# An audio tower in one launch: the first layer norm's offset moved into the feed-forward's biases

### What does this kernel compute?

```python
def _layer_norm(x, g, b):
    m = x.mean(-1, keepdims=True)
    v = ((x - m) ** 2).mean(-1, keepdims=True)
    return (x - m) / jnp.sqrt(v + EPS) * g + b
...
def _forward(x, l_in_w, l_in_b, l_out_w, l_out_b, ln1_g, ln1_b, ff_w1, ff_b1, ff_w2, ff_b2, ln2_g, ln2_b, m_in_w, m_in_b, m_out_w, m_out_b):
    B, L, D = x.shape
    amp = jnp.abs(jnp.fft.rfft(x, axis=1))
    feat = jax.lax.stop_gradient(jnp.concatenate([x[:, -1:, :], amp], axis=1))
    src = feat + _pos_encoding(feat.shape[1], D)[None]
    a = _mha(src, l_in_w, l_in_b, l_out_w, l_out_b)
    src = _layer_norm(src + a, ln1_g, ln1_b)
    ff = jax.nn.relu(src @ ff_w1.T + ff_b1) @ ff_w2.T + ff_b2
    src = _layer_norm(src + ff, ln2_g, ln2_b)
    out = _mha(src, m_in_w, m_in_b, m_out_w, m_out_b)
    tau = jnp.clip(jax.nn.softplus(out[:, -1:, :]) / DIV_BASE, 0.01, 1.0)
...
    w = powers / powers.sum(-1, keepdims=True)
    return jnp.einsum('bdk,blkd->bld', w, xw)
...
# h = _L0_tok_ref(x, ...), the function above; then
h = h + _L0_attn_ref(_layernorm(h, axis=-1), L0_attn_W_qkv, L0_attn_W_out, L0_attn_b_out)
h = h + _L0_ffn_ref(_layernorm(h, axis=-1), L0_ffn_Wg, L0_ffn_bg, L0_ffn_W1, L0_ffn_b1, L0_ffn_W2, L0_ffn_b2)
```

### What was edited?

VectorE's product of the first norm goes straight into enc[0], without the offset, and ScalarE's pass over it is gone (the second norm keeps its own). The offset is put back in two places: two one-column matmuls multiply ff1 by it, and the result is added to ffb1 (ffb1e); and it is added to ffb2 (ffb2e) for the residual sum. Both are worked out once, in out_bias. The order of calls changes in many places on three engines; shown are those of the first norm, of the feed-forward and of the experts. The hunks that are left out only change the order of calls, and the list of semaphores' names.

```diff
@@ -137,6 +137,7 @@
         amp = amp2
         VL = sb("VL", [P, 2, P])
         boe = sb("boe", [P, 1])
+        ffb1e, ffb2e = sb("ffb1e", [P, 2]), sb("ffb2e", [P, 1])
 
         vleft_in = shared("encoder", [P, PAIRS, 16, LEFT])
         Qs1 = shared("encoder", [P, 2 * HALF, GR, TOK])
...
@@ -444,18 +445,18 @@
                                      scale=-0.5).then_inc(S[f"rstd_ready{k}"], 1)
 
             def normalised(k, c):
-                h, cl = c // 2, c % 2
-                act.wait_ge(S[f"lnn_ready{k}"], c + 1)
-                nc.scalar.activation(enc[k][:, 2 * c:2 * c + 2, :], lnn[:, 2 * c:2 * c + 2, :], ACT.Identity,
-                                     bias=col[f"b{k + 1}"]).then_inc(S[f"enc_ready{k}"], 1)
+                act.wait_ge(S["lnn_ready1"], c + 1)
+                nc.scalar.activation(enc[1][:, 2 * c:2 * c + 2, :], lnn[:, 2 * c:2 * c + 2, :], ACT.Identity,
+                                     bias=col["b2"]).then_inc(S["enc_ready1"], 1)
 
             def relu_step(h, cl, k):
                 c = 2 * h + cl
+                act.wait_ge(S["boe_ready"], 1)
                 act.wait_ge(S["ff1_done"], 2 * c + k + 1)
                 if c >= 2:
                     act.wait_ge(S["ff2_done"], c - 1)
                 nc.scalar.activation(relu[:, c % 2, k, :, :], psum[:, OWN * h + 2:OWN * h + 4, 0:2 * TOK], ACT.Relu,
-                                     bias=col["ffb1"][:, k:k + 1]).then_inc(S["relu_ready"], 1)
+                                     bias=ffb1e[:, k:k + 1]).then_inc(S["relu_ready"], 1)
 
             def tau_query(h):
                 act.wait_ge(S["s2t_done"], h + 1)
...
@@ -606,27 +607,25 @@
             centred(0, 1)
             weights(20)
             variance(0, 0)
+            variance(0, 1)
             weights(21)
-            variance(0, 1)
-            normalised(0, 0)
             weights(22)
-            normalised(0, 1)
             weights(23)
+            weights(24)
             relu_step(0, 0, 0)
-            weights(24)
+            relu_step(0, 0, 1)
             weights(25)
-            relu_step(0, 0, 1)
+            weights(26)
             relu_step(0, 1, 0)
+            weights(27)
             relu_step(0, 1, 1)
-            weights(26)
-            weights(27)
             centred(1, 0)
             centred(1, 1)
             weights(28)
             weights(29)
             variance(1, 0)
+            weights(30)
             variance(1, 1)
-            weights(30)
             weights(31)
             normalised(1, 0)
             normalised(1, 1)
...
@@ -636,8 +635,6 @@
             centred(0, 3)
             variance(0, 2)
             variance(0, 3)
-            normalised(0, 2)
-            normalised(0, 3)
             relu_step(1, 0, 0)
             tau_out(0)
             relu_step(1, 0, 1)
...
@@ -715,23 +712,23 @@
             deviation(1, 3)
             gelu(1, 2)
             gelu(1, 3)
-            norm2_parts(2)
             gelu(1, 4)
             gelu(1, 5)
-            norm2_parts(3)
             gelu(1, 6)
             gelu(1, 7)
+            norm2_parts(2)
             gelu(2, 0)
+            norm2_parts(3)
             gelu(2, 1)
-            norm2_transposed(4)
-            norm2_transposed(5)
             gelu(2, 2)
             gelu(2, 3)
             gelu(2, 4)
             gelu(2, 5)
-            norm2_transposed(6)
+            norm2_transposed(4)
             gelu(2, 6)
             gelu(2, 7)
+            norm2_transposed(5)
+            norm2_transposed(6)
             norm2_transposed(7)
             gelu(3, 0)
             gelu(3, 1)
...
@@ -867,6 +864,8 @@
             def out_bias():
                 dve.wait_ge(S["ld_enc"], 16)
                 dve.wait_ge(S["boe_done"], 1)
+                nc.vector.tensor_tensor(ffb1e[:, :], bank[DEN_BANK][:, 1:3], col["ffb1"], ALU.add)
+                nc.vector.tensor_tensor(ffb2e[:, :], col["b1"], col["ffb2"], ALU.add)
                 nc.vector.tensor_tensor(boe[:, :], bank[DEN_BANK][:, 0:1], col["bo"], ALU.add).then_inc(S["boe_ready"], 1)
                 dve.wait_ge(S["boe_ready"], 1)
 
...
@@ -910,14 +909,14 @@
                 h, cl = c // 2, c % 2
                 dve.wait_ge(S[f"zc_ready{k}"], c + 1)
                 dve.wait_ge(S[f"spread_done{k}"], c + 1)
-                nc.vector.tensor_tensor(two_of(lnn, c), two_of(zc, c), pair_bank(OWN * h + cl),
-                                        ALU.mult).then_inc(S[f"lnn_ready{k}"], 1)
+                nc.vector.tensor_tensor(two_of(lnn if k else enc[0], c), two_of(zc, c), pair_bank(OWN * h + cl),
+                                        ALU.mult).then_inc(S["lnn_ready1" if k else "enc_ready0"], 1)
 
             def feed_forward(h, cl):
                 c = 2 * h + cl
                 dve.wait_ge(S["ff2_done"], c + 1)
                 dve.wait_ge(S["enc_ready0"], c + 1)
-                nc.vector.scalar_tensor_tensor(two_of(z[1], c), pair_bank(OWN * h + cl), col["ffb2"],
+                nc.vector.scalar_tensor_tensor(two_of(z[1], c), pair_bank(OWN * h + cl), ffb2e[:, :],
                                                two_of(enc[0], c), ALU.add, ALU.add).then_inc(S["z_ready1"], 1)
 
             head32 = col["head32"].unsqueeze(1).to_broadcast([P, HALF, 32])
...
@@ -1213,20 +1212,20 @@
             normalised(1, 0)
             normalised(1, 1)
             tau_query(0)
+            tau_keys(0)
             divide(7)
-            tau_keys(0)
+            attention_out(2)
             tau_max(0)
-            attention_out(2)
             attention_out(3)
             tau_normalise(0)
             centred(0, 2)
             centred(0, 3)
             tau_probs(0)
+            tau_context(0)
             normalised(0, 2)
-            normalised(0, 3)
-            tau_context(0)
             tau_values(0)
             tau_out(0)
+            normalised(0, 3)
             window_weights(0)
             window(0)
             window(1)
...
@@ -1502,7 +1501,10 @@
             def out_bias():
                 pe.wait_ge(S["ld_enc"], 16)
                 pe.wait_ge(S["max_ready"], 4 * HALF - 1)
-                mm(bank[DEN_BANK][:, 0:1], col["wo"], col["bv"], start=True, stop=True).then_inc(S["boe_done"], 1)
+                mm(bank[DEN_BANK][:, 0:1], col["wo"], col["bv"], start=True, stop=True)
+                for k in range(2):
+                    last = mm(bank[DEN_BANK][:, k + 1:k + 2], ff1[0:D, k, :], col["b1"][0:D, :], start=True, stop=True)
+                last.then_inc(S["boe_done"], 1)
 
             def attention_out(c):
                 h, cl = c // 2, c % 2
...
@@ -1861,35 +1863,35 @@
             centred(0, 0)
             centred(0, 1)
             shifted_scores(19)
+            variance(0, 0)
             shifted_scores(20)
             weighted(4, 0, 0)
-            variance(0, 0)
             variance(0, 1)
             shifted_scores(21)
             weighted(4, 0, 1)
+            shifted_scores(22)
             normalised(0, 0)
-            shifted_scores(22)
-            normalised(0, 1)
-            feed_in(0, 0, 0)
             weighted(4, 1, 0)
             shifted_scores(23)
             weighted(4, 1, 1)
+            normalised(0, 1)
+            feed_in(0, 0, 0)
             shifted_scores(24)
             weighted(5, 0, 0)
             shifted_scores(25)
             feed_in(0, 0, 1)
+            feed_out(0, 0, 0)
             weighted(5, 0, 1)
-            feed_out(0, 0, 0)
+            shifted_scores(26)
             feed_in(0, 1, 0)
+            weighted(5, 1, 0)
+            shifted_scores(27)
             feed_out(0, 0, 1)
-            shifted_scores(26)
+            weighted(5, 1, 1)
             feed_in(0, 1, 1)
-            weighted(5, 1, 0)
             feed_out(0, 1, 0)
             feed_out(0, 1, 1)
             centred(1, 0)
-            shifted_scores(27)
-            weighted(5, 1, 1)
             centred(1, 1)
             shifted_scores(28)
             weighted(6, 0, 0)
...
```

More of the change, by code:

```diff
@@ L252, in audio_tower @@
                  "vx_zero v_one den_done rden_ready pv_done ot_ready wo_done z_ready0 z_ready1 ctr_done0 ctr_done1 lsq_ready0 lsq_ready1 "
-                 "var_done0 var_done1 sdev_ready0 sdev_ready1 rstd_ready0 rstd_ready1 spread_done0 spread_done1 lnn_ready0 lnn_ready1 zc_ready0 zc_ready1 enc_ready0 enc_ready1 ff1_done relu_ready ff2_done "
+                 "var_done0 var_done1 sdev_ready0 sdev_ready1 rstd_ready0 rstd_ready1 spread_done0 spread_done1 lnn_ready1 zc_ready0 zc_ready1 enc_ready0 enc_ready1 ff1_done relu_ready ff2_done "
                  "tau_q tau_q_ready tau_u tau_u_ready tau_s tau_m tau_e tau_p_ready s2t_done s2t_ready pT_done "
@@ L596, in _ @@
             weights(12)
-            left_exp(1)
             weights(13)
@@ L600, in _ @@
             weights(15)
+            left_exp(1)
             weights(16)
@@ L675, in _ @@
             norm1_centred(2)
+            norm2_squares(0)
             norm1_centred(3)
-            norm2_squares(0)
             norm2_squares(1)
```

(62 more changed lines are left out.)

### Where does the old version spend its time?

One profiled execution on the slowest core, in us unless ns is written; L12 is line 12 of the kernel. 1 busy time (PEld: TensorE's weight loads), 2 busy tenths in 40 slices (PEclk: granted clock), 3 DMA queues, 4 the chain that ended last, 5 costly groups with the idle time before them and its releaser, 6 DMA issues. The chain is left out here.

```text
span 283.3 us, 6209 instructions
## 1 busy us (share of the span) xinstructions
PE 239.8 (85%) x2536; PEld 171.0 (60%) x2536; DVE 131.0 (46%) x334; ACT 144.8 (51%) x289; POOL 32.4 (11%) x68
## 2 busy tenths in 40 slices
PE   1986998799998999887897878467799589999994
PEld 1854687677876656654445858465478355567662
DVE  3254765227532423345766547796534721741111
ACT  1347833313225646343675112464732998658882
POOL 6012126000240087000000000000000000000000
PEclk9999996558999999996899695955999999999999
DMA  7750000000000000000000000000000000010010
GB/s 179 269 202 2 0 3 3 2 0 2 6 2 0 2 2 0 2 2 0 0 5 0 0 0 2 0 0 0 2 1 2 0 16 3 19 33 13 16 24 17
DMA packets 8779, 5.91 MB, mean 21 GB/s; under 512 B 8112, under 2 KB 8112, under 8 KB 8624
## 3 DMA queue, kind: packets, MB, share of 16 engines
q1 hardware_dynamic: 8320, 3.77, 4.9%
q10 hardware_dynamic: 432, 1.75, 1.9%
HBM read 4.60 MB, written 0.92 MB: 19 GB/s over the span
## 5 line engine op out<-in xcount | busy, mean ns | idle before, releaser
L552 ACT ACTIVATE early<-psum,pk_att,scale 128x450 f32<-128x450 f32 x64 | 45.4, 727 | 18.5 <-PE psum L1735 16.6
L1743 PE MATMUL psum<-early,pk_ffn 128*64 128x225 f32 x256 | 35.5, 358 | 3.0 <-ACT early L552 2.4
L425 ACT ACTIVATE arena<-psum 128x520 f32<-128x520 f32 x32 | 19.3, 603 | 35.1 <-PE psum L1476 35.1
L1476 PE MATMUL psum<-arena 32*128 32x130 f32 x256 | 27.6, 331 | 3.4 <-ACT arena L425 3.4
L832 DVE TENSOR_REDUCE mbuf<-psum 128x4 f32<-128x520 f32 x32 | 21.3, 695 | 19.3 <-PE psum L1428 19.3
L1476 PEld LDWEIGHTS psum<-arena 32*128 32x128 f32 x256 | 21.4, 219 | 8.4 <-issue 8.0
L1743 PEld LDWEIGHTS psum<-early,pk_ffn 128*64 128x64 f32 x256 | 16.8, 136 | 11.9 <-ACT early L552 6.6
L1732 PE MATMUL psum<-arena,amp 128*64 128x450 f16 x128 | 23.4, 354 | 0.1
L1735 PE MATMUL psum<-arena,amp 96*64 96x450 f16 x128 | 23.4, 354 | 0.0
L1497 PE MATMUL psum<-arena 128*32 128x130 f32 x512 | 22.1, 297 | 0.0
L1428 PE MATMUL psum<-arena 32*128 32x130 f32 x256 | 21.4, 339 | 0.8 <-ACT EL L418 0.6
(11 more groups left out here) (234 smaller groups left out, 442.9 us busy)
## 6 DMA issues: line engine op xcount, KB each, us to landing
pk_enc<-pack_enc_dram SPq DMA_DIRECT2D x1, 1061.5 KB, 8.3
arena<-x_dram SPq DMA_DIRECT2D x4, 256.0 KB, 4.7
out_dram<-osb SPq DMA_DIRECT2D x16, 56.0 KB
pk_ffn<-pack_ffn_dram ACTq DMA_DIRECT2D x1, 768.0 KB, 5.3
pk_qkv<-pack_qkv_dram SPq DMA_DIRECT2D x1, 690.0 KB, 6.7
pk_att<-pack_att_dram ACTq DMA_DIRECT2D x1, 625.5 KB, 3.8
pk_dft<-pack_dft_dram ACTq DMA_DIRECT2D x1, 320.0 KB, 3.7
out_dram<-osb SPq DMA_DIRECT2D x8, 0.5 KB
```

Of the source, the lines that this page charges most:

```text
L425: nc.scalar.activation(ET[:, b % 4, two, :, :].rearrange("p i g n -> p i (g n)"), psum[:, OWN * h:OWN * h + 2, 0:GR * TOK], ACT.Exp, scale ...
L552: nc.scalar.activation(hid[:, e, :], bank[up_bank(t, e)][:, 0:2 * LOUT], ACT.Gelu, bias=col["eb1"][:, e:e + 1], scale=inv_up).then_inc(S[" ...
L1476: last = mm(bank[OWN * h + e][:, TOK * g:TOK * g + TOK], Ks[h][32 * i:32 * i + 32, n, g, 0:P], Qs[h][32 * i:32 * i + 32, n, g, :], start=T ...
L1743: last = mm(bank[sum_bank(t)][64 * s:64 * s + 64, 0:LOUT], down[:, e, :], hid[:, e, LOUT * s:LOUT * s + LOUT], start=e == 0, stop=False)
```

### What were the times without the change?

| what | value |
|---|---|
| time, median of 2 runs | 292.06 us (291.3 to 292.82) |
| the profiled execution's own time | 285.05 us |
| its span | 283.3 us |
| TensorE busy (matmuls) | 239.8 us, 85% |
| ScalarE busy | 144.8 us, 51% |
| VectorE busy | 131.0 us, 46% |
| mean granted TensorE clock | 0.904 of full speed |

### What happened to the run time?

New time over old: 1.0345, so slower.

| | kernel before | changed kernel |
|---|---|---|
| time, median | 288.15 us (286.14 to 299.12, 10 runs) | 299.1 us (294.14 to 309.49, 11 runs) |
| profiled execution: time, span | 285.05, 283.3 us | 300.27, 298.4 us |
| TensorE busy (matmuls) | 239.8 us | 256.2 us |
| ScalarE / VectorE busy | 144.8 / 131.0 us | 142.8 / 132.3 us |
| mean granted TensorE clock | 0.904 | 0.851 |

The kernel became slower: ratio 1.0345, 95% interval 1.0281 to 1.0409. Every ratio with an interval compares only the executions in the faster of two states that each kernel shows, while a median takes all of them, so the medians need not divide to the ratio. The 292.06 us given as the time of before was the median of its first two runs.

The account below looks back on a forecast made before the run. The prediction took TensorE's chain to bound all three stretches; gains of 0.3, 0.8 and 0.8 us, with nothing for added work, gave about 1.9 us off 292.06 us, so 290.2 us, range 287.0 to 293.5.

Parts of the forecast that it names:

- The first step: First half of the encoder's norms: TensorE bounds it and hides four ScalarE copies; gain 0.3 us, at most 0.83 us.
- The second step: Second half's norms: without ScalarE's two copies the feed-forward and a tau-chain matmul start earlier; gain 0.8 us, at most about 1.0.
- The third step: ScalarE's gelus behind the table load: two casts move behind six gelus, the load stays; gain 0.8 us, at most 1.2 us.
- The added work: Two one-column matmuls and two additions of one or two columns, far ahead of their use: costs nothing.
- The way to the other side: Behind the changed stretch: TensorE's clock low for 9 us more, costing some 4 us, near 296 us; slower by over 2%: 0.05.

### Why was the prediction wrong?

The measured outcome, 299.1 against 288.15 us with a ratio of 1.0345, has one main cause: the new order of calls in the second half's attention and the first half's norms keeps TensorE at the lower clock level for longer. In the profiled executions it is 47 us instead of 21 us up to the first tau query, the step that ends this stretch, and that query comes 12.8 us later (their spans lie 15.1 us apart, the medians of the kernels 11.0). With the order of before put back on the three engines up to that point, and all else of the change kept, the kernel took 288.67 us beside 288.59. With the fold taken out and the new order kept it took 299.37 us beside 290.69. What the change is named for, the fold of the offset into the biases, is not the cause: alone, in the old order, it took 289.93 us beside 290.69, ratio 1.0045 (0.9994 to 1.0096).

- The first step said that in the first half the change can hardly pay, from TensorE being busy 27.17 of 28.00 us between 90 and 118 us, and counted 0.3 us. As a statement on the fold it agrees with the one trace there is: alone, it brought the first tau query from 118.8 to 118.6 us. (Two of ScalarE's passes fall away in that half; the prediction had all four there.) As a statement on the change it is the step that failed. It priced that stretch by its idle time and took the rest as fixed work, although the diff moves more than 20 of TensorE's calls in it and ahead of it. The rest was not fixed: those matmuls last about 1.7 times as long at the lower level (16 weighted sums 1.09 instead of 0.65 us), and from 98 to 122 us of the changed kernel TensorE was busy without pause at that level.
- The second step counted 0.8 us in the second half, from ScalarE's two copies leaving the way to the feed-forward. From the end of the spread matmuls to the feed-forward's first matmul the way shortened by 0.95 us (1.53 to 0.58 us), so its size was right. Its ground was right only together with VectorE's new order: with the fold alone the feed-forward started at 130.06 us instead of 130.03, held behind a matmul that waits for VectorE's copy.
- The third step counted 0.8 us from two casts of 0.61 us moving behind six gelus. They brought nothing: 14.80 us instead of 14.74 from the first gelu behind the table load to the gates. TensorE set the pace there (busy 12.99 of the 14.00 us from 226.5 to 240.5 us of before), and ScalarE now idles where the casts stood. A wait of 2.4 us was in that view, but it ended ahead of the casts.
- The added work was put at nothing. It costs 0.2 us: the two one-column matmuls put 0.82 instead of 0.60 us between the start of the bias matmul and the next stage's.
- The sum, a gain of 1.9 us on 292.06, is not seen even where the clock's loss is gone: 288.67 beside 288.59 us with the old order up to the first tau query and the new order behind it. Where the second step's 0.95 us went was not followed.
- The way to the other side was named: the clock, with 9 us more at the lower level, 4 us and 296 us, behind the changed stretch at 131 to 140 us. The mechanism and its price per us were right (over all executions 0.45 us for each us), the place and the size were not: 26 us more by the first tau query, most of it in the attention stretch. It had a chance of 0.05 with a range that ended at 293.5 us; the profile of before, with a fifth of its span at the lower level, was ground for more.

Why the order matters to the clock stays open. In the old order the engine leaves the lower level between 63.6 and 65.1 us, near a place where the matmuls of scores and of shifted scores run at once in different rows. In the new order that pair is apart, and the engine stays low until 72, 82 or 84 us in three kernels, or rises at 61 us and falls again at 70 and at 98 us in the changed one. Against the pair as the cause stand two readings: in the kernel before, the weighted sums behind it still took 1.10 us, as at the lower level, and another such pair near 60 us left seven of the eight kernels low. Putting back the 46 calls around the pair alone gave a ratio of 1.0155 (1.003 to 1.028), and the loss was gone only with the order of the norms and of the other two engines put back too. With these 46 calls alone in the new order the kernel took 297.99 us beside 284.79, some 3 us of it besides the clock. No run moved the pair alone.

The Trainium skill, in "TensorE: Matmul & The Clock Gate", section "What's actually happening", says that the throttled state is the default and that activity releases it, and that the gate knows two levels. The trace agrees with the two levels: whole windows read 0.50 or 1.00, and the values between them are mixtures. Being busy did not by itself release the lower level here: from 102 to 118 us of the changed kernel TensorE was busy 16.00 of 16.00 us and stayed at 0.50.

### What carries over to other kernels?

Take the granted clock of every stretch as an output of the order of work, not as a property of the stretch: where a profile has TensorE at the lower level for 54 of 283 us, a diff that reorders its list can move more time by the clock than by any instruction it removes. Read all of a diff's reordering, not only that around the named change, and time the reordering by itself: here it cost 3% and the named change nothing that was seen. When an operation leaves a chain, check what stands ahead of its consumer in that engine's list: the fold had the feed-forward's input ready some 0.5 us sooner behind the matmuls before it, and the feed-forward did not start sooner until another engine's list was changed too.

### What did the runs show of the hardware that was not expected?

- TensorE can be fully busy and stay at the lower level: 24 us in the changed kernel (98 to 122 us), busy for the whole length of the windows that cover them. Before it fell at 98 us it had been busy 3.49 of 4.00 us; before it rose at 122 us, 4.00 of 4.00.
- Equal busy time can hide unequal work: 5.00 of 5.00 us held 63 matmuls (60 to 65 us, new order up to the tau query) and 74 in the kernel before in the same window, at the same 0.50. The Trainium skill, in "Trainium Kernel Development and Optimization", section "Performance Expectations", calls matmul busy time a bad metric for how close a kernel is to its limit, because matmuls are pipelined; the trace agrees, with those numbers.
- The clock can differ where the work does not: the changed kernel's profiled execution reads 0.60 from 26 to 28 us and 0.55 from 28 to 30 us, that of before 1.00 in both, though all three lists are the same up to there. Of the eight kernels' profiled executions four read lower at 26 to 30 us and four did not, and the kernel with all of the new order but without the fold is among the latter.
